# Rows of B and C of a state-space layer: spread over the partitions by DMA from DRAM in place of TensorE products and ScalarE copies

### Which function is being tuned?

```python
def layers(x):
    x = x + layernorm(attention(layernorm(x)))        # 16 heads of 64, rotary, causal
    x = x + layernorm(experts64(layernorm(x)))        # 64 experts, 6 of them weighted
    x = x + layernorm(state_space(layernorm(x)))
    return x + layernorm(experts8(layernorm(x)))

def state_space(x):
    x_in, z = split(x @ W_in.T)                       # 256 channels each
    u = silu(conv4(x_in) + conv_b)
    dt, B, C = split(u @ W_xproj.T, (1, 16, 16))      # per token: 1, 16 and 16 numbers
    delta = softplus(dt @ W_dt.T + b_dt)
    for t in tokens:                                  # h: 256 channels x 16 states
        h = exp(delta[t] * A) * h + delta[t] * B[t] * u[t]
        y[t] = sum_over_states(h * C[t])
    return ((y + u * D) * silu(z)) @ W_out.T
```

### What does the change do?

B and C are written by VectorE as 32 rows to a piece of SBUF (the space of `y1`, which is in use later), stored to a tensor in DRAM once a pass, and each row is then loaded back with a broadcast over 128 partitions, issued by SyncE in the order of the slots. `Bs` and `Cs` keep their two buffers; a load for state s+2 waits until state s has been read. The loads of the attention's weights, issued by the same engine, are put between the slots. The row of dt is made by a product of `u` with its column of W_xproj, broadcast over 128 columns. The product and copy of each row, and the split of B and C in a high and a low part, are gone.

```diff
--- before.py
+++ after.py
@@ tiles
-        pick_r = sb("pick_r", [P, 33], F32R)
...
-        bc_r = piece(S, dt=F32R, lane="B")
+        bc = y1[0:2 * DS, :]
...
+        bc_rows = nc.dram_tensor("bc_rows", (2 * DS, S), F32, kind="Internal").ap()
@@ SyncE (block.sync)
+                    def load_wqk(p):
+                        if p >= 2:
+                            sp.wait_ge(sem["proj_made"], 4 * (p - 1))
+                        sp.dma_start(wqk[:, p % 2, :, :].bitcast(F32), wqk_split[p]).then_inc(sem[f"wqk{p % 2}"], 16)
+
+                    def load_row(dst, name, s, row):
+
+                        sp.dma_start(dst[:, s % 2, :], bc_rows[row:row + 1, :].broadcast_to([P, S])).then_inc(sem[f"{name}{s % 2}"], 16)
+
+                    def slot(k):
+                        if not B:
+                            return
+                        if k == 2:
+                            sp.wait_ge(sem["bc_done"], 1)
+                            sp.dma_start(bc_rows, bc).then_inc(sem["bc_stored"], 16)
+                            sp.wait_ge(sem["bc_stored"], 16)
+                            for s in range(2):
+                                load_row(Cs, "Cs_in", s, DS + s)
+                            sp.wait_ge(sem["conv_done"], NI)
+                            for s in range(2):
+                                load_row(Bs, "Bs_in", s, s)
+                        s, odd = divmod(k - DECAY, 2)
+                        if odd and 2 <= s + 2 < DS:
+                            sp.wait_ge(sem["dBu_done"], NI * (s + 1))
+                            load_row(Bs, "Bs_in", s + 2, s + 2)
+                        s, odd = divmod(k - READ, 2)
+                        if odd and 2 <= s + 2 < DS:
+                            sp.wait_ge(sem["hc_done"], NI * (s + 1))
+                            load_row(Cs, "Cs_in", s + 2, DS + s + 2)
...
-                        for p in range(NP):
-                            if p >= 2:
-                                sp.wait_ge(sem["proj_made"], 4 * (p - 1))
-                            sp.dma_start(wqk[:, p % 2, :, :].bitcast(F32), wqk_split[p]).then_inc(sem[f"wqk{p % 2}"], 16)
-
+                        for p in range(2):
+                            load_wqk(p)
+                    for n in range(H):
+                        for k in range(3 * n, 3 * n + 3):
+                            slot(k)
+                        if A and n % 2 == 0 and n // 2 + 2 < NP:
+                            load_wqk(n // 2 + 2)
@@ TensorE
-                            last = mm(bk[7][0:64, :], wx[:, i, :], u[:, i, :], start=(i == 0), stop=(i == NI - 1))
+                            last = mm(bk[7][0:2 * DS, :], wx[:, i, 0:2 * DS], u[:, i, :], start=(i == 0), stop=(i == NI - 1))
...
-                    def spread_row(row):
-
-                        return mm(bk[5][:, :], pick_r[:, row:row + 1].broadcast_to([P, P]), bc_r[:, :], start=True, stop=True)
-
                     def spread_dt():
+
+                        wx = sm("wx").rearrange("p (i n) -> p i n", n=64)
                         pe.wait_ge(sem["sz_done"], NI)
-                        pe.wait_ge(sem["bc_done"], 2)
-                        spread_row(2 * DS).then_inc(sem["dt_made"], 1)
-
-                    def spread(m):
-
-                        if m == 0:
-                            pe.wait_ge(sem["xs_done"], NI)
-                        else:
-                            pe.wait_ge(sem["spread_kept"], m)
-                        spread_row(m // 2 + (DS if m % 2 else 0)).then_inc(sem["spread_made"], 1)
+                        for i in range(NI):
+                            last = mm(bk[5][:, :], wx[:, i, 2 * DS:2 * DS + 1].broadcast_to([P, P]), u[:, i, :], start=(i == 0), stop=(i == NI - 1))
+                        last.then_inc(sem["dt_made"], 1)
...
                         if 0 <= k - SUM < NU and (k - SUM) % NI == 0:
                             sum_states((k - SUM) // NI)
-                        if 0 <= k - SPREAD < NU:
-                            spread(k - SPREAD)
@@ ScalarE
-                        m = k - SPREAD
-                        if 0 <= m < NU:
...
-                            ac(dst[:, s % 2, :], bk[5][:, :], ACT.Copy).then_inc(sem["spread_kept"], 1)
@@ VectorE
-                            V.tensor_copy(bc_r[0:64, :], bk[7][0:64, :]).then_inc(sem["bc_done"], 1)
-                            dve.wait_ge(sem["bc_done"], 1)
-                            V.tensor_tensor(bc_r[64:128, :], bk[7][0:64, :], bc_r[0:64, :].bitcast(F32), ALU.subtract).then_inc(sem["bc_done"], 1)
+                            V.tensor_copy(bc, bk[7][0:2 * DS, :]).then_inc(sem["bc_done"], 1)
...
-                            dve.wait_ge(sem["spread_kept"], 2 * s + 2)
+                            dve.wait_ge(sem[f"Cs_in{s % 2}"], 16 * (s // 2 + 1))
...
+                                dve.wait_ge(sem["bc_stored"], 16)
                                 V.tensor_copy(y1, hc[:, 1, :]).then_inc(sem["y1_done"], 1)
@@ GpSimd
-                            pool.wait_ge(sem["spread_kept"], 2 * s + 1)
+                            pool.wait_ge(sem[f"Bs_in{s % 2}"], 16 * (s // 2 + 1))
```

More of the change, by code:

```diff
@@ L55 @@
     ("alog", NI * DS), ("dskip", NI), ("wout", NI * D)])
-ONCE, NONCE = columns([("eye", P), ("mask", P), ("sel", 1024), ("pick", 33), ("gate", E), ("wr", E2)])
+ONCE, NONCE = columns([("eye", P), ("mask", P), ("sel", 1024), ("gate", E), ("wr", E2)])
 PART_OFF = [0, 512, 1024, 896]
@@ L283, in _ @@
                         dve.wait_ge(s0["once_in"], 16)
-                        for t, name in ((ident_r, "eye"), (mask_r, "mask"), (pick_r, "pick"), (sel_r, "sel"), (gate_h, "gate")):
+                        for t, name in ((ident_r, "eye"), (mask_r, "mask"), (sel_r, "sel"), (gate_h, "gate")):
                             nc.vector.tensor_copy(t[:, :], on(name))
@@ L303, in layers_kernel @@
             x0_used lg_made lg_exp comb_turned comb_ask combT_done g_made u_made silu_done u_kept act1_done c_made hid_done down_made
-            xz_made xin_done sz_done conv_done u_done xp_made bc_done dt_made xs_done sp_exp sp_w1 sp_ln delta_done
-            spread_made spread_kept dA_done dBu_done scan_done hc_done y_made y1_done y2_done out_made
+            xz_made xin_done sz_done conv_done u_done xp_made bc_done bc_stored dt_made xs_done sp_exp sp_w1 sp_ln delta_done
+            Bs_in0 Bs_in1 Cs_in0 Cs_in1 dA_done dBu_done scan_done hc_done y_made y1_done y2_done out_made
             l2_made l2_exp l2_ask p2_ask p2_turned pT2_done up2_made relu_done p2_made h2_done down2_made""".split()
@@ L310, in layers_kernel @@
         SLOTS = 3 * H
-        SPREAD, DECAY, SCAN, READ, SUM = 7, 8, 9, 10, 11
+        DECAY, SCAN, READ, SUM = 8, 9, 10, 11
         SUMMED = 42
@@ L342, in _ @@
                             sp.dma_start(x0[:, :, :], x_src.rearrange("o (t p) d -> (o p) t d", p=P)).then_inc(sem["x_in_"], 16)
-                        for p in range(NP):
-                            if p >= 2:
-                                sp.wait_ge(sem["proj_made"], 4 * (p - 1))
-                            sp.dma_start(wqk[:, p % 2, :, :].bitcast(F32), wqk_split[p]).then_inc(sem[f"wqk{p % 2}"], 16)
+                        for p in range(2):
[5 more added lines that the diff above has]
+                            load_wqk(n // 2 + 2)
+                    if A:
                         def load_wu(c):
@@ L431, in xproj @@
                         for i in range(NI):
-                            last = mm(bk[7][0:64, :], wx[:, i, :], u[:, i, :], start=(i == 0), stop=(i == NI - 1))
+                            last = mm(bk[7][0:2 * DS, :], wx[:, i, 0:2 * DS], u[:, i, :], start=(i == 0), stop=(i == NI - 1))
                         last.then_inc(sem["xp_made"], 1)
-                    def spread_row(row):
-                        return mm(bk[5][:, :], pick_r[:, row:row + 1].broadcast_to([P, P]), bc_r[:, :], start=True, stop=True)
                     def spread_dt():
+                        wx = sm("wx").rearrange("p (i n) -> p i n", n=64)
                         pe.wait_ge(sem["sz_done"], NI)
-                        pe.wait_ge(sem["bc_done"], 2)
-                        spread_row(2 * DS).then_inc(sem["dt_made"], 1)
-                    def spread(m):
-                        if m == 0:
-                            pe.wait_ge(sem["xs_done"], NI)
-                        else:
-                            pe.wait_ge(sem["spread_kept"], m)
-                        spread_row(m // 2 + (DS if m % 2 else 0)).then_inc(sem["spread_made"], 1)
+                        for i in range(NI):
+                            last = mm(bk[5][:, :], wx[:, i, 2 * DS:2 * DS + 1].broadcast_to([P, P]), u[:, i, :], start=(i == 0), stop=(i == NI - 1))
+                        last.then_inc(sem["dt_made"], 1)
                     def sum_states(s):
                         pe.wait_ge(sem["hc_done"], NI * s + 1)
+                        if s == 0:
+                            pe.wait_ge(sem["bc_done"], 1)
```

(5 more changed lines are left out.)

### Where does the old version spend its time?

How to read it: one execution, slowest core, us unless ns; L and a number is a source line. 1 busy time by engine, 2 the same in 40 slices (tenths; PEclk the granted TensorE clock), 3 DMA queues, 4 the chain that set the end, 5 groups by cost and what they waited for, 6 DMA issues and landing times. The chain is left out here.

```text
span 3143.1 us, 29372 instructions
## 1 busy us (share of the span) xinstructions
PE 2609.8 (83%) x8784; PEld 1417.0 (45%) x8784; DVE 1883.2 (60%) x3513; ACT 1345.7 (43%) x2833; POOL 1307.9 (42%) x1229
## 2 busy tenths in 40 slices
PE   2888988897888988888888988889788898889654
PEld 1444544454444544454444544445444554445312
DVE  3333478635785358744686457863587546764485
ACT  3333355343544345433554435543454435444341
POOL 0333356332563327533473425633275334643241
PEclk9888988897888979889897989889798898879855
DMA  6002000201002010020001100020100200001000
GB/s 265 21 14 79 28 21 14 71 13 35 14 14 72 11 35 21 7 79 26 21 14 54 33 31 21 14 72 11 35 21 7 79 25 21 14 26 57 5 0 3
DMA packets 34836, 110.21 MB, mean 35 GB/s; under 512 B 3169, under 2 KB 12385, under 8 KB 33761
## 3 DMA queue, kind: packets, MB, share of 16 engines
q1 hardware_dynamic: 34656, 108.08, 10.2%
HBM read 97.45 MB, written 10.62 MB: 34 GB/s over the span
## 5 line engine op out<-in xcount | busy, mean ns | idle before, releaser
L1310 POOL TENSOR_SCALAR work<-work 128x128 f32<-128x128 f32 (+3 forms) x512 | 382.0, 763 | 507.9 <-DVE work L1120 507.9
L1337 POOL TENSOR_TENSOR work<-work 128x512 f32<-128x512 f32 x264 | 338.5, 1282 | 510.0 <-ACT work L901 483.0
L828 ACT ACTIVATE work<-bank,work 128x128 f32<-128x128 f32 (+3 forms) x512 | 266.9, 524 | 593.6 <-DVE work L1112 591.0
L560 PE MATMUL bank<-work 64*128 64x128 f32 (+3 forms) x1024 | 496.0, 571 | 15.7 <-ACT work L828 15.0
L1112 DVE TENSOR_REDUCE work<-bank 128x1 f32<-128x128 f32 (+3 forms) x512 | 237.9, 486 | 347.2 <-PE bank L561 346.9
L1211 DVE TENSOR_TENSOR work<-work,bank 128x512 f32<-128x512 f32 x256 | 175.9, 687 | 450.0 <-PE bank L683 450.0
L1295 POOL TENSOR_TENSOR work_b<-work_b 128x512 f32<-128x512 f32 x256 | 300.4, 1185 | 190.6 <-ACT work_b L787 101.0
L1011 DVE TENSOR_TENSOR_SCAN work_b<-work_b 128x512 f32<-128x512 f32 x256 | 351.1, 1372 | 38.8 <-ACT work_b L795 25.4
L392 PE MATMUL bank<-xT_h_a,workr 128*128 128x512 f32 x784 | 329.6, 420 | 0.0
L1303 POOL TENSOR_TENSOR work<-work 128x512 f32<-128x512 f32 x128 | 227.8, 1780 | 230.5 <-DVE work L1106 230.1
L575 PE MATMUL bank<-ident_r,work 128*128 128x128 f32 x1280 | 203.1, 293 | 118.6 <-ACT work L836 109.6
(11 more groups left out here) (208 smaller groups left out, 4368.3 us busy)
## 6 DMA issues: line engine op xcount, KB each, us to landing
workr<-wqk_split SPq DMA_DIRECT2D x64, 512.0 KB, 3.3
workr<-wg_low SPq DMA_DIRECT2D x24, 704.0 KB, 4.3
work<-in_wd SPq DMA_DIRECT2D x24, 704.0 KB, 4.1
workr<-wu_low SPq DMA_DIRECT2D x32, 512.0 KB, 3.6
wqk_split<-workr SPq DMA_DIRECT2D x16, 256.0 KB, 10.8
work<-in_wg SPq DMA_DIRECT2D x1, 2112.0 KB, 16.4
work<-in_wu SPq DMA_DIRECT2D x1, 2112.0 KB, 21.4
wg_low<-workr SPq DMA_DIRECT2D x2, 1056.0 KB, 4.1
```

Source lines behind the costliest of these rows:

```text
L560: mm(o, q_rot[r, p % 2, rows], k_rot[r, p % 2, 0:N], start=True, stop=False)
L828: ac(prob[:, n % 2, PROB_OFF[qb]:PROB_OFF[qb] + N], o[:, c0:c0 + N], ACT.Exp, bias=nmax[:, un % 8:un % 8 + 1], accum_out=rsum[:, un % 8:un ...
L1310: Q.tensor_scalar(a, a, rinv[:, c:c + 1], 0.0, ALU.mult, ALU.add).then_inc(sem["norm_done"], 1)
L1337: Q.tensor_tensor(hid[:, j % NHID, :], sg[:, j % 2, :], su, ALU.mult).then_inc(sem["act1_done"], 1)
```

### How fast was the old version?

| what | value |
|---|---|
| time, median of 3 runs (lowest to highest) | 3185.03 us (3179.32 to 3196.39) |
| span of the profiled execution | 3143.1 us |
| mean granted TensorE clock | 0.860 |
| TensorE busy | 2609.8 us (83%) |
| VectorE busy | 1883.2 us (60%) |
| ScalarE busy | 1345.7 us (43%) |
| GpSimd busy | 1307.9 us (42%) |
| share of the 16 DMA engines | 10.2% |

### What did the forecast say?

It took TensorE and VectorE as both nearly full, TensorE slightly more, in 7 of 9 passes. Of 138 us of TensorE work saved it counted 0.4, 55 us: 3185 - 55 = 3130 us, 8 times in 10 between 3065 and 3190.

### Did it help?

Run time went up by 1.9%.

The changed kernel takes 3243.8 us (median of 4 runs, 3233.8 to 3258.2) against 3182.4 us for the kernel before (3179.3 to 3196.4): a ratio of 1.0192, with a 95% interval of 1.0156 to 1.0229. It is slower. Most of the difference lies in one kind of stage, the attention of a pass that also has a scan.

A forecast was written before the change was run, and what follows sets the result against it.

The forecast's parts named there:

- Every row is asked for a whole state ahead of use, so I expect no wait for them.: In the attention-with-scan stage, 32 row loads a pass, asked for about 9 us ahead, would cause no wait.
- The load engines are idle, so there is room.: Load engines idle over nine tenths of the attention-with-scan stage; loads twice the rows' size land in 3.3 us.
- The clock as the way to the other side: Without spread products the clock falls to 0.75; seven stretches grow about 125 us, to 3255 us; slower overall had chance 0.11.
- 138 us of TensorE work less: Seven passes lose 159 us of spread products on TensorE, less 7 x 3.0 us for the dt row.
- four tenths: Share of the 138 us counted as gain, 55 us, as VectorE soon sets the pace and neighbouring products overlap.
- VectorE setting the pace: In the attention-with-scan stage VectorE keeps all its scans, so it soon becomes the limit once TensorE's products go.
- The last pass gives almost nothing: In the last pass VectorE is the limit, so removing products and copies there saves almost nothing.

### Why was the prediction wrong?

The prediction was 3130 us, faster by 55 us; the changed kernel took 3243.8 us, 61 us slower than before. The main cause is that the attention's weights come late. SyncE issues both them and the new row loads, in one order and one queue; with nothing changed but the weights issued two heads earlier, the same kernel took 3130.3 us, and TensorE's wait for them fell from 66.8 to 4.1 us. That is 113.5 us less by the medians, and 101 us less when each is set against the kernel before as measured beside it (3182.4 and 3170.0 us). That 3130.3 us is also the predicted number is chance: it is the time of another kernel than the one predicted, and its gain is 33 to 40 us and not 55.

- **"Every row is asked for a whole state ahead of use, so I expect no wait for them."** This is the step that failed, and it failed by what it left out. It was right of the rows: the trace shows no engine waiting for one, and they land in 3.3 us in the median. But it asked only when the new transfers would arrive, and not what they would do to the transfers already issued by the same engine. Before, the weights of a pair of heads were asked for as soon as their buffer was free. In the change they stand in program order behind waits on VectorE and GpSimd, a store and its completion, and the row loads. The load that stood behind the round trip through DRAM left TensorE idle for 5.17 us in the pass shown; moved forward by itself it gave back 50 us (this and the next gain are taken against the kernel before as measured beside each run). The later ones landed in 4.6 to 4.8 us where they took 3.2 to 3.3 before, and cost TensorE about 1 us each; moved by themselves they gave back 62 us. Passing through the waits alone, without any of the new transfers, gave a ratio of 1.0026 (0.9994 to 1.0059) to the kernel before, no measurable loss. Which part of the rest is the round trip, the time SyncE takes to issue the rows, and their bytes stays open.

- **The load engines are idle, so there is room.** Their mean share in the stages rose only from 0.05 to between 0.18 and 0.20, so this was true and beside the point. The share says nothing of the order inside a queue. The Trainium skill, in "DMA: Bandwidth & Descriptors", section "Queues, rings and completion order", says that SyncE owns one ring on each of the 16 DMA engines and that each consumes its descriptors in ring order. The trace agrees: weights issued behind row loads land about 1.5 us later (median over all of them 4.8 against 3.3 us; 3.1 to 3.4 us in the one pass without row loads), although the 16 engines are busy a fifth of the time. No run issued the rows from another engine, so it isn't shown that the order counts and not only the shared engines.

- **The clock as the way to the other side.** The prediction named a falling clock as its strongest rival, from TensorE being less occupied without the spread products, at 3255 us. The time was close, the reason was not. The clock did fall, from 0.860 to 0.823 in the profiled executions, and in the stages with a scan to between 0.76 and 0.80. (In later runs of the kernel before it was 0.846 to 0.860.) Putting the products back, with nobody reading them, raised it to 0.842 and left the time at 3248.8 us. Issuing the weights early raised it to 0.849 and took the time to 3130.3 us. The late weights are what made the fall expensive: of the 118.8 us that the seven stages gave back in the traces, 44.9 us were idle time of TensorE and 73.9 us were the same matmuls at a higher clock. The Trainium skill, in "TensorE: Matmul & The Clock Gate", section "HAM oscillation — how this bites in real kernels", describes a kernel in which waits for DMA send the clock down, so that each burst after a wait starts slow. The long waits of this trace agree: in the pass shown, the wait of 5.17 us began at the full 2.4 GHz, and the products behind it started at 1.2 GHz (clock 0.50 for 10.2 us). The short waits of about 1 us do not: the clock had fallen before them, and with them the stretch at 1.2 GHz lasted 13.7 us where it lasted 6.8 us without, so that a head of 15.2 us took 18.4 us.

- **The sum: 138 us of TensorE work less, of which four tenths count.** The four tenths, 55 us, are the term that was too large. The work went, and it was worth far less. Products of the same shape put back into the kernel with the early weights had 171.8 us of busy time and cost 13.9 us. The gain of the idea itself, with the weights in time, is 1.0% (0.9843 to 0.995), which is 33 us by the ratio and 40 us by the medians of that comparison (3170.0 and 3130.3 us), not 55. VectorE setting the pace was the right reading for one of two heads in the pair that was looked at: with the weights in time, in the head without projections at the full clock, it is busy 10.86 of 12.0 us; in the head after it, at a clock of 0.78, TensorE is the busier of the two (13.48 against 12.46 of 15.2 us). VectorE's busy time in the seven stages is the same in all three kernels (1082 us before, 1080 us in the changed kernel with the weights late and with them early). The part of the gain that is not the products', some 26 us by the medians, I put down to ScalarE's copies and the waits tied to them; that is only argued and was not tried by itself.

- **The last pass gives almost nothing.** It gave little, 3.6 us: the stretch of its 32 scans, with VectorE busy 83.7 of 93.5 us before, became 89.9 us long. But it gave no less than the others, which the prediction expected to bring it all: with the weights in time the seven stages were 1435.3 - 1414.2 = 21.1 us shorter in the traces, 3.0 us each.

### What carries over to other kernels?

A transfer added to an engine's queue can delay every transfer issued after it there, through its waits and through its bytes, however idle the DMA engines are. Before adding one, list what that engine already issues, when each item is needed, and what it will now stand behind; issue first what an engine would otherwise stop for, as early as its buffer allows. Waits of TensorE can cost more than they last where they bring the clock down or go with a longer stretch at the low clock: here 45 us of idle time went together with 74 us of slower matmuls. And the busy time of an engine's products overstates what taking them away brings: 172 us of them cost 14.

### What did the hardware show that was not expected?

- 256 products of 128x512 with 171.8 us of busy time cost 13.9 us when they were put back into the passes with a scan, and they raised the mean granted clock of the run from 0.849 to 0.859.
- In the kernel with the late weights the same products raised the granted clock from 0.823 to 0.842 and bought no time: 3248.8 against 3243.8 us, and 1.026 against 1.0192 as ratios to the kernel before. A better clock reading was no gain by itself.
- A row of 2 KB in DRAM, loaded to all 128 partitions (256 KB written), lands in 3.3 us in the median, as long as a plain load of 512 KB took in the kernel before.
- A wait of 3.7 to 6.3 us of TensorE began at the full clock and ended at the low one in seven of seven passes. Waits of about 1 us fell into stretches that were already low; these lasted mostly 13.7 us, and 6.8 us in the kernel that had no such waits.
